# Second expert layer in plain float32 instead of a three-product split, with its bias on VectorE

## The diff under test

`expert` multiplies the unsplit gelu output by the unsplit Wd in plain float32: four products of 128 columns for a tile, where it had four float32r products of 256 columns (high half by both halves of Wd), four of 128 columns (low half by the high one), and one of 256 columns for the bias. The bias of the expert, times the probability, is added to the residual on VectorE ahead of the product (`with_bias`), which needs the experts' offsets in VectorE's registers. The splitting of Wd, of the bias and of the gelu output is gone, on ScalarE and on VectorE.

```diff
             def hidden_hi(i, s):
                 act.wait_ge(h2_done, i + 1)
                 if not (isinstance(i, int) and i < 2):
-                    act.wait_ge(hl_done, i * 2 - 2)
+                    act.wait_ge(y_done, i - 1)
                 for h in range(KH):
                     act.activation(hid2[:, s, h, :], ps[:, H2B + 2 * s + h // 2, (h % 2) * 2 * P:(h % 2 + 1) * 2 * P],
                                    ACT.Gelu, bias=b1c[:, h:h + 1]).then_inc(gelu2_done, 1)
-                    if h == 2:
-                        act.wait_ge(gelu2_done, i * KH + 2)
-                        if not (isinstance(i, int) and i < 2):
-                            act.wait_ge(y_done, i - 1)
-                        act.copy(hh[:, s, 0:2, :], hid2[:, s, 0:2, :]).then_inc(hh_done, 1)
-                act.wait_ge(gelu2_done, i * KH + KH)
-                act.copy(hh[:, s, 2:4, :], hid2[:, s, 2:4, :]).then_inc(hh_done, 1)
...
-                if c == 2:
-
-                    act.wait_ge(wd_in, 16)
-                    for k in range(KH):
-                        ks = slice(k * E, (k + 1) * E)
-                        act.copy(wd2[:, ks, 0, :], wdraw[:].rearrange("p (k d) -> p k d", d=D)[:, ks, :]).then_inc(wdh_done, 1)
...
-            def hidden_lo(i, s):
-                for j in range(2):
-                    js = slice(j * KH // 2, (j + 1) * KH // 2)
-                    dve.wait_ge(hh_done, i * 2 + (j + 1))
-                    nc.vector.tensor_tensor(hl[:, s, js, :], hid2[:, s, js, :], hh[:, s, js, :].bitcast(F32),
-                                            ALU.subtract).then_inc(hl_done, 1)
...
+            def experts_of(i, n):
+
+                _, es = nc.values_load_multi_w_load_instructions(
+                    tab[0:1, 1, bass.ds(i * 2, 2 * n)], engines=[mybir.EngineType.DVE], min_val=0, max_val=(E - 1) * D,
+                    skip_runtime_bounds_check_because="the table holds min(e, E - 1) * D, e a sum of comparisons")
+                return es
+
+            def with_bias(i, k, es):
+
+                if not (isinstance(i, int) and i < 2):
+                    dve.wait_ge(out_done, i - 1)
+                for t in range(2):
+                    last = nc.vector.scalar_tensor_tensor(out=half2[:, k % 2, t, :], in0=bdb[:, bass.ds(es[t], D)],
+                                                          scalar=rows2[:, k, t, D + 2:D + 3],
+                                                          in1=rows2[:, k, t, 0:D], op0=ALU.mult, op1=ALU.add)
+                last.then_inc(base_done, 1)
...
                 dve.wait_ge(y_done, i + 1)
+                dve.wait_ge(base_done, i + 1)
                 if ocount is not None:
                     dve.wait_ge(stored[s], ocount)
                 for t in range(2):
-                    last = nc.vector.scalar_tensor_tensor(out=half2[:, s, t, :], in0=ps[:, YB + s, t * 2 * D:t * 2 * D + D],
-                                                          scalar=rows2[:, k, t, D + 2:D + 3],
-                                                          in1=rows2[:, k, t, 0:D], op0=ALU.mult, op1=ALU.add)
-                last.then_inc(half_done, 1)
-                dve.wait_ge(half_done, i + 1)
-                for t in range(2):
-                    last = nc.vector.scalar_tensor_tensor(out=o2[:, s, t, :],
-                                                          in0=ps[:, YB + s, t * 2 * D + D:(t + 1) * 2 * D],
+                    last = nc.vector.scalar_tensor_tensor(out=o2[:, s, t, :], in0=ps[:, YB + s, t * D:(t + 1) * D],
                                                           scalar=rows2[:, k, t, D + 2:D + 3],
                                                           in1=half2[:, s, t, :], op0=ALU.mult, op1=ALU.add)
                 last.then_inc(out_done, 1)
...
-                if c == 10:
-                    wd_lo(0)
                 if c == 11:
-                    wd_lo(1)
                     normalise2(0, 0, 32)
-                    wd_lo(2)
...
-            hidden_lo(0, 0)
             for c in range(11):
                 route(NB - 1, 1, c)
...
             def expert(i, s, es):
 
-                pe.wait_ge(hl_done, i * 2 + 1)
+                pe.wait_ge(gelu2_done, i * KH + KH // 2)
                 if not (isinstance(i, int) and i < 2):
                     pe.wait_ge(out_done, i - 1)
                 for t in range(2):
-                    e = es[t]
-                    both = ps[:, YB + s, t * 2 * D:(t + 1) * 2 * D]
-                    upper = ps[:, YB + s, t * 2 * D:t * 2 * D + D]
-                    ts = slice(t * P, (t + 1) * P)
-
+                    y = ps[:, YB + s, t * D:(t + 1) * D]
                     for k in range(KH):
                         if t == 0 and k == KH // 2:
-                            pe.wait_ge(hl_done, i * 2 + 2)
-                        wk = wd2[:, k * E:(k + 1) * E, :, :].rearrange("p e h d -> p (e h d)")
-                        nc.tensor.matmul(both, hh[:, s, k, ts], wk[:, bass.ds(e, 2 * D)], start=(k == 0), stop=False)
-                        nc.tensor.matmul(upper, hl[:, s, k, ts], wk[:, bass.ds(e, D)], start=False, stop=False)
-                    last = nc.tensor.matmul(both, pick0[:], bd2[:].rearrange("p e h d -> p (e h d)")[:, bass.ds(e, 2 * D)],
-                                            start=False, stop=True)
+                            pe.wait_ge(gelu2_done, i * KH + KH)
+                        last = nc.tensor.matmul(y, hid2[:, s, k, t * P:(t + 1) * P], wd2[:, k, bass.ds(es[t], D)],
+                                                start=(k == 0), stop=(k == KH - 1))
                 last.then_inc(y_done, 1)
```

More of the change, by code:

```diff
@@ L163, in bass_gnn_moe_kernel @@
         two = ctx
-        wdraw = sb("wdraw", [P, KH * E * D], F32, two)
+        wd2 = sb("wd2", [P, KH, E * D], F32, two)
         rows2 = sb("rows2", [P, RING, 2, ROW], F32, two)
@@ L168, in bass_gnn_moe_kernel @@
         fill = sb("fill", [P, RAW * G * BN - KH * E * D - RING * 2 * ROW - 4 * D], F32, two)
-        wd2 = sb("wd2", [P, KH * E, 2, D], F32R, two)
         bdb = sb("bdb", [P, E * D], F32, two)
@@ L173, in bass_gnn_moe_kernel @@
         hid2 = sb("hid2", [P, 2, KH, 2 * P], F32, two)
-        hh = sb("hh", [P, 2, KH, 2 * P], F32R, two)
-        hl = sb("hl", [P, 2, KH, 2 * P], F32R, two)
         ids = sb("ids", [P, 2, 2], U32, two)
-        bd2 = sb("bd2", [P, E, 2, D], F32R, two)
         half2 = sb("half2", [P, 2, 2, D], F32, two)
-        pick0 = sb("pick0", [P, P], F32R, two)
         o2 = sb("o2", [P, 2, 2, D], F32, two)
@@ L201, in bass_gnn_moe_kernel @@
         early_done = sem("early_done")
-        wd_in, bd_in, wdh_done, wdl_done = sem("wd_in"), sem("bd_in"), sem("wdh_done"), sem("wdl_done")
+        wd_in, bd_in = sem("wd_in"), sem("bd_in")
         rows_in = [sem(f"rows_in{s}") for s in range(RING)]
         n2_done, t2_done, xh2_done, xl2_done = sem("n2_done"), sem("t2_done"), sem("xh2_done"), sem("xl2_done")
-        h2_done, gelu2_done, hh_done, hl_done = sem("h2_done"), sem("gelu2_done"), sem("hh_done"), sem("hl_done")
-        y_done, half_done, out_done = sem("y_done"), sem("half_done"), sem("out_done")
-        bdh_done, bdl_done, pick_in = sem("bdh_done"), sem("bdl_done"), sem("pick_in")
+        h2_done, gelu2_done = sem("h2_done"), sem("gelu2_done")
+        y_done, base_done, out_done = sem("y_done"), sem("base_done"), sem("out_done")
         o_done = [sem(f"o_done{s}") for s in range(RING)]
@@ L284, in _ @@
             sp.wait_ge(lo_done, NB * NH - (RAW - 2) * HC)
-            sp.dma_start(wdraw[:], wd).then_inc(wd_in, 16)
+            sp.dma_start(wd2[:].rearrange("p k n -> p (k n)"), wd).then_inc(wd_in, 16)
             sp.wait_ge(part_done, NB * NH)
@@ L685, in rows_of_tiles @@
                 nc.vector.tensor_copy(tab[:, 0, first:first + n], rj[:, 0:n])
-                then(nc.vector.tensor_scalar(ej[:, 0:n], ej[:, 0:n], float(E - 1), float(2 * D), ALU.min, ALU.mult))
+                then(nc.vector.tensor_scalar(ej[:, 0:n], ej[:, 0:n], float(E - 1), float(D), ALU.min, ALU.mult))
                 nc.vector.tensor_copy(tab[:, 1, first:first + n], ej[:, 0:n]).then_inc(done, 1)
@@ L762, in combine @@
                 nc.vector.tensor_copy(ids[:, s, :], rows2[:, k, :, D + 3].bitcast(U32)).then_inc(o_done[k], 1)
[L764 to L769, removed]
             early_table(0)
@@ L787, in _, with steps2 @@
                     ln_lo2(0, 0)
[L788 to L791, removed]
             ln_lo2(1, 1)
             normalise2(2, 2, 32)
-            hidden_lo(0, 0)
             for c in range(11):
                 route(NB - 1, 1, c)
-            def steps2(i, r, k, c_ok=True, n_ok=True, t_ok=True, h_ok=True, ocount=None):
+            def steps2(i, r, k, es, c_ok=True, n_ok=True, t_ok=True, ocount=None):
                 if t_ok:
@@ L804, in steps2 @@
                     normalise2(i + 3, (k + 3) % RING, (r + (k + 3) // RING + 1) * 32)
+                with_bias(i, k, es[2 * k:2 * k + 2])
                 if c_ok:
```

(22 more changed lines are left out.)

## The computation

```
x = x + relu([LN(x), adj @ LN(x)] @ W + b)          # x 8192x128, adj 8192x8192
z = LN(x)
H = gelu(z @ W1 + b1)                               # 8192x512, exact gelu
probs = softmax(H @ Wg + bg)                        # 8 experts
e = argmax(probs)                                   # one expert for each token
x = x + probs[e] * (H @ Wd[e] + bd[e])              # Wd 8x512x128
```

## Baseline

| | |
|---|---|
| time, median of 3 (lowest, highest) | 1026.29 us (1025.5, 1026.71) |
| the profiled execution: its time, its span | 1027.39 us, 1025.6 us |
| busy, share of the span | PE 95%, PEld 78%, DVE 84%, ACT 76%, POOL 39% |
| 900 to 1000 us (tail): busy us of 100 | PE 99.89, PEld 99.39, DVE 89.53, ACT 78.03, POOL 57.67 |
| 860 to 900 us (passage): busy us of 40, granted clock | PE 34.41, DVE 31.48, ACT 24.27, POOL 26.58; 0.92 |
| second layer, float32r, 256 columns (L1055) | 288 records, mean 334 ns |
| second layer, float32r, 128 columns (L1056) | 288 records, mean 222 ns |
| bias product (L1057) | 72 records, mean 332 ns |
| plain float32 product of the first stage (L945), 256 columns | 128 records, mean 396 ns |

### Profiler output for the unedited kernel

How to read it: one execution, slowest core, us unless ns; L and a number is a source line. 1 busy time by engine, 2 the same in 40 slices (tenths; PEclk the granted TensorE clock), 3 DMA queues, 4 the chain that set the end, 5 groups by cost and what they waited for, 6 DMA issues and landing times.

```text
span 1025.6 us, 17418 instructions
## 1 busy us (share of the span) xinstructions
PE 977.3 (95%) x5056; PEld 803.5 (78%) x5057; DVE 856.5 (84%) x1434; ACT 776.1 (76%) x1045; POOL 404.8 (39%) x446
## 2 busy tenths in 40 slices
PE   5889999999999999999999999999999996899994
PEld 3777787878787878778787878787878784899994
DVE  4778888888888888889898988888888886898894
ACT  6877787777777777777777777787878775677773
POOL 5773203242414241414141424242424245655554
PEclk9999999999999999999999999999999998999998
DMA  8666898999898989898989899998999982122220
GB/s 322 219 228 221 332 365 328 361 334 366 335 365 330 366 337 367 336 350 351 368 338 359 335 351 349 346 353 337 361 339 354 345 326 64 56 80 70 71 64 20
DMA packets 58960, 294.77 MB, mean 287 GB/s; under 512 B 8730, under 2 KB 19485, under 8 KB 26033
## 3 DMA queue, kind: packets, MB, share of 16 engines
q1 hardware_dynamic: 54432, 285.80, 75.1%
q0 software_dynamic: 4352, 8.53, 2.3%
q10 hardware_dynamic: 144, 0.07, 0.0%
HBM read 285.24 MB, written 9.65 MB: 288 GB/s over the span
## 4 chain that ended last, share of the span: by engine, by line
PE 72%; POOL 12%; DVE 7%; issue 3%; ACT 2%; DMA 2%; DVEq 0%; POOLq 0%; SPq 0%; ACTq 0%
PE ps L918 21%; PE ps L920 21%; PE ps L919 21%; PE ps L1055 4%; POOL ms L844 3%; POOL rs L856 2%; DVE lo L479 2%; DVE st L486 2%; POOL md L845 2%; POOL md L848 1%; POOL vs L846 1%; PE ps L1056 1%; ACT hi L323 1%; PE ps L1057 1%; PE ps L936 1%
## 5 line engine op out<-in xcount | busy, mean ns | idle before, releaser
L479 DVE TENSOR_TENSOR lo<-raw,hi 128x1024 fp32r<-128x1024 f32 x512 | 613.1, 1223 | 66.3 <-ACT hi L323 44.7
L323 ACT CAST hi<-raw 128x1024 fp32r<-128x1024 f32 x512 | 532.8, 1053 | 148.6 <-PE ps L920 141.9
L918 PE MATMUL ps<-hi,zh 128*128 128x512 f32 x1024 | 408.1, 399 | 10.2 <-DVE lo L479 9.7
L920 PE MATMUL ps<-hi,zl 128*128 128x512 f32 x1024 | 399.8, 390 | 0.0
L919 PE MATMUL ps<-lo,zh 128*128 128x512 f32 x1024 | 399.0, 390 | 0.0
L918 PEld LDWEIGHTS ps<-hi,zh 128*128 128x128 f32 x1024 | 192.2, 188 | 72.5 <-DVE lo L479 19.5
L920 PEld LDWEIGHTS ps<-hi,zl 128*128 128x128 f32 x1024 | 192.2, 188 | 41.4
L919 PEld LDWEIGHTS ps<-lo,zh 128*128 128x128 f32 x1024 | 192.5, 188 | 37.0
L844 POOL TENSOR_TENSOR ms<-st 128x4 f32<-128x4 f32 x32 | 36.1, 1127 | 335.2 <-DVE st L486 331.2
L869 POOL DMA_INDIRECT buckets<-rows,slot x64 | 68.8, 1074 | 164.5 <-DVE slot L628 148.7
L860 POOL TENSOR_TENSOR ex<-cst,df 128x32 f32<-128x32 f32 x16 | 99.7, 6228 | 49.5 <-DVE df L595 49.5
(11 more groups left out here) (116 smaller groups left out, 918.6 us busy)
## 6 DMA issues: line engine op xcount, KB each, us to landing
raw<-in_adj SPq DMA_DIRECT2D x256, 1024.0 KB, 5.5
xg<-in_x SPq DMA_DIRECT2D x32, 256.0 KB, 4.8
rows<-buckets SPq DMA_DIRECT2D x72, 66.0 KB
wdraw<-in_wd SPq DMA_DIRECT2D x1, 2048.0 KB, 10.7
out<-o,ids POOLq DMA_INDIRECT x72
buckets<-rows,slot POOLq DMA_INDIRECT x64, 5.0
buckets<-padrows SPq DMA_DIRECT2D x9, 66.0 KB, 1.8
bdb<-in_bd SPq DMA_DIRECT2D x1, 512.0 KB, 3.4
```

The costliest lines, as they stand in the source:

```text
L323: act.copy(hi[:, j % HL, :], raw[:, c % RAW, h, :]).then_inc(hi_done, 1)
L479: nc.vector.tensor_tensor(lo[:, j % HL, :], raw[:, c % RAW, h, :], hi[:, j % HL, :].bitcast(F32), ALU.subtract).then_inc(lo_done, 1)
L918: nc.tensor.matmul(dst, ah, bh, start=start, stop=False)
L920: return nc.tensor.matmul(dst, al, bh, start=False, stop=stop)
```

## On the chip

Change in run time: -1.7%.

| | before | after |
|---|---|---|
| time, median of 4 (lowest, highest) | 1026.5 us (1025.5, 1027.23) | 1009.07 us (1008.72, 1009.23) |
| ratio, 95% interval | | 0.983 (0.9813 to 0.9847) |
| 920 to 980 us: a pair, on average | 3.74 us | 3.43 us |

A forecast was written before the change was run, and what follows sets the result against it. The prediction took TensorE to bound the kernel in the tail. 1026.3 us, less 8.7 for shorter pairs and 4 for the passage, plus 1 for register loads, gave about 1014.5 us, range 1006 to 1022.

The forecast's parts named there:

- The pace of a pair: Tail, TensorE: 16 expert records at 0.115 to 0.12 us, about 1.88 us, make a pair 0.29 us shorter.
- the weight load sets the pace: Expert on TensorE: weight loads, not streaming of about 0.107 us, seem to space 128-column records, 0.115 to 0.12 us apart.
- The strongest case against the forecast: Expert: unhidden 0.188 us weight loads make 16 records take 3.0 us, kernel about 1052 us; chance of slower 0.07.
- The number of pairs: Tail: some 30 pairs after the passage run at TensorE's pace and gain, 8.7 us in all.
- The passage: Between the stages: two delays on the chain to the first stores go, about 4 us.
- The second delay: Passage: the last block's routing stood on VectorE behind the first pair's low half, 2.3 us.
- The first: Passage: the low half of the last block's rows waited behind the splitting of Wd, 1.9 us.
- The step that failed: Tail: TensorE, busy 99.89 of 100 us, is the bound; VectorE and ScalarE only get further from it.
- VectorE's register loads: VectorE, once in six pairs: may give back 1 to 2 us; 1 us entered the sum.

## Looking back

### Why the prediction was right, and why its gain was too small

The change made the kernel 17.4 us faster (1026.5 to 1009.07, ratio 0.983, interval 0.9813 to 0.9847), where 11.8 us were forecast. The cause is twofold: TensorE needs 0.30 us less for a pair, and the splitting work that is gone had held TensorE up, on VectorE, in the passage between the stages and in the first ten pairs. Leaving out one splitting subtraction, with TensorE's work unchanged, gave 5.9 us by itself.

**The pace of a pair: right, in size and in mechanism.** The forecast was 16 records, 0.115 to 0.12 us apart, instead of 18, and 0.29 us less for a pair. Measured: 0.111 us apart, and 3.43 us for a pair instead of 3.74. In the kernel before with only the low half of the gelu output left out, where TensorE's rows show no wait in the steady part, a pair takes 3.73 us; so 0.30 us is TensorE's own part. That the size comes out so well is in part luck: from its first record to the next product the expert fell from 2.17 to 1.70 us, 0.47 less and not 0.29, and 0.16 us came back where plain and float32r products meet (the expert's first record starts 0.22 us behind the product before it, where it was 0.14; the second hidden product 0.20 behind the first, where it was 0.12). That the weight load sets the pace was an assumption, and the runs bear it out: with 64 instead of 128 columns streamed, the 16 records take the same 1.70 us, and the kernel 1010.11 us; and the bf16 products that count the tokens start 0.03 us apart, so no fixed time for a record is the limit. The Trainium skill, page "TensorE: Matmul & The Clock Gate", section "LDWEIGHTS (loading the stationary operand)", gives the time of a load as its columns divided by 1.2, in ns, an estimate of 107 ns for 128 columns; the 0.111 us between loads in this trace agrees. The strongest case against the forecast, a load of 0.188 us that is not hidden, did not come: loads of 0.19 us start 0.111 us apart, so they overlap.

**The number of pairs: too small.** The forecast let 30 pairs gain. All 33 intervals from pair 1 to pair 34 gained 0.31 us, about 10.2 us instead of 8.7.

**The passage: about right in sum, partly by luck.** The forecast was 4 us for two delays that go, 1.9 us behind the split of Wd and 2.3 us behind the first pair's gelu subtraction, and the expert of pair 1 started 3.8 us earlier (measured from the copy of the last aggregate). The second delay was there, but was worth less: with the gelu subtraction alone left out of the kernel before, the exponentials began 2.5 us sooner behind the transposes and the expert of pair 1 only 1.0 us sooner, because it waits for counts that TensorE computes at a fixed place in its own order. The first was worth more: with the split of Wd and of the bias alone put back, the kernel took 1012.1 us, 3.0 us more. 1.9 us of it is the wait of the last block's subtraction behind one of Wd, the size that was forecast. The rest goes with a longer time at half the clock for TensorE, which the forecast did not have. How much of it the split causes stays open: in three kernels with no split of Wd that run the same instructions up to there, the half clock lasted 3.05, 3.9 and 6.0 us beyond that subtraction, and with the split it was 6.3 us there and 5.2 us in the kernel before, so the whole of it can come by itself.

**The step that failed: "In the tail TensorE bounds the kernel", and so VectorE's lighter load there is worth nothing.** That was read from 900 to 1000 us, where TensorE is busy 99.89 of 100 us. Just before, it does not hold: while VectorE also computed the table of the late tiles, pairs came 4.4 to 4.9 us apart, TensorE waited for the low half of the gelu output at each, and VectorE, with 3.3 us of work in a pair of 3.74 us, needed until pair 9 to catch up. Up to pair 11 these pairs cost 4.8 us over the steady pace before and 2.9 us after, 2.0 us of gain at no place in the sum. The run that shows it has TensorE's work unchanged: the kernel before without that subtraction took 1020.6 us, 5.9 us less, and 4.4 of the 4.8 us were gone (by its profile the other parts are 1.0 us in the passage, 0.4 to 0.5 us in the later pairs and 0.4 us at the end). The kernel after keeps 2.9 us because its faster pairs come upon two other waits, for the first stores and for late rows.

**More than a sum of terms.** With the new expert, but with the split of the gelu output still made and waited for, the kernel took 1023.37 us: 3.2 us of gain. The pairs then take 3.63 us and not 3.43, and the first pairs are as slow as before. 14.3 of the 17.4 us would be lost. The shorter expert is worth its full 0.30 us for a pair only with the split gone. VectorE's work for a pair fell by that from 3.26 us to 35.47 / 60 x 3.43 = 2.0 us, and ScalarE's from 2.97 to 1.84; which of the two, or the place of the subtraction at the end of VectorE's step, held the pairs at 3.63 us was not tried. A ledger by runs that differ by one part: 5.9 us for the subtraction left out (1026.53 to 1020.6); 8.5 us for the step from there to the new expert without any split of the gelu output but with that of Wd (1020.6 to 1012.1); 3.0 us for the split of Wd (1012.1 to 1009.07). They add to 17.4, and hold for this order of the steps alone.

**Small terms.** 1 us was set against the gain for VectorE's register loads. No cost shows: in the steady part every pair takes 3.43 us, also those where the loads fall. They were not tried by themselves, nor was the bias on VectorE. From pair 34 to the end it is 1.0 us shorter (18.69 to 17.65), a term that the forecast left out; before, TensorE waited twice for a low half there, and each of the last combines did both of its halves after a store had landed.

The size of the miss, by terms: 1.5 us for the pairs not counted, 2.0 us for the first pairs, 1.0 us for the loads, 1.0 us at the end, less 0.2 us in the passage: 5.3 of 5.6 us.

### What to carry to other kernels

A busy share from the middle of a stage says nothing of its first steps: list the starts of the repeated unit through the whole stage, and look at each interval above the steady one for what it waited for. When a change takes work off an engine that is "not the bound", ask how near it is to the bound once the other engine gets faster: here the work taken off VectorE was worth more than the shorter multiplication by itself. With short moving operands, count weight loads, not columns: 18 loads to 16 gave 0.30 us, and halving the columns gave none.

### What was not expected of the hardware

A plain float32 product of 128 columns is two records and takes no longer than its two weight loads, 2 x 0.111 us, whether 128 or 64 columns are streamed (16 records took 1.70 us with either). The float32r pair that it replaces, 256 and 128 columns against a high and a low half, took (952.01 - 951.08) / 4 = 0.23 us, so the plain product costs no more here, and the 256-column product for the bias falls away.

TensorE's granted clock was 0.50, the lower of its two levels (1.2 GHz), in the passage of all six kernels. In the kernel after it was still 1.00 from 847.27 to 853.00 us, a stretch in which TensorE was busy 2.3 of 5.7 us, and fell behind it. How long it stayed low differed by 3.0 us between kernels that run the same instructions there (until 3.05, 3.9 and 6.0 us after the last block's subtraction began).
